# One MoE / attention / MoE block on one core: the last rows of the second expert stage normalised on DVE, its late tile list cut into pieces

### What is the reference?

```python
def _L0_ffn_ref(x, scale, centroids, up_w, down_w):       # 8 experts, dim 128, hidden 256
    xn = _rms_norm(x, scale)
    ids = jnp.argmin(_dist2(xn, centroids), axis=-1)
    out = jnp.zeros_like(x)
    for e in range(N_EXPERTS):
        h = jnp.einsum('bsd,dh->bsh', xn, up_w[e])
        a, g = jnp.split(h, 2, axis=-1)
        y = jnp.einsum('bsh,hd->bsd', a * jax.nn.silu(g), down_w[e])
        out = jnp.where((ids == e)[..., None], y, out)
    return out + x
x = L0_attn_inputs                                          # (8, 512, 128) f32
x = x + 0.5 * _L0_ffn_ref(_layernorm(x), ...)
x = x + _L0_attn_ref(_layernorm(x), ...)                    # a decaying scan over each row of 512
x = x + 0.5 * _L0_ffn_ref(_layernorm(x), ...)
return x
```

### Which lines change?

The silu table is loaded on ACT right after the last seeds are read. The rows of batches 6 and 7 are normalised on DVE instead of ACT, inside the expert stage, after `place(3)`. The residual of the last group (`x2_residual`, four small operations) moves behind the first two low parts. The late half of `list_tiles` becomes `list_late`, one seventh after each of the first seven tiles. Three more warm-up matmuls stand ahead of the last `ranks2`. The early `list_tiles` is written without its `late` branches and computes what it did.

```diff
@@ -307,6 +307,7 @@
         x2_rows_ready = sem("x2_rows_ready")
         xn_act_ready = sem("xn_act_ready")
         xn_pool_ready = sem("xn_pool_ready")
+        xn_dve_ready = sem("xn_dve_ready")
         xn_stored = sem("xn_stored")
         xn_transposed = sem("xn_transposed")
         xn_t_ready = sem("xn_t_ready")
@@ -374,8 +375,10 @@
             if f == 0:
                 engine.wait_ge(xn_act_ready, b + 1)
                 engine.wait_ge(xn_pool_ready, b + 1)
+            elif b < GROUPS2[-1][0]:
+                engine.wait_ge(xn_act_ready, B + b + 1)
             else:
-                engine.wait_ge(xn_act_ready, B + b + 1)
+                engine.wait_ge(xn_dve_ready, b - GROUPS2[-1][0] + 1)
 
         def tile_here(engine, f, j):
 
@@ -777,8 +780,6 @@
                 if 3 <= i:
                     transposed_copy(1, i - 3)
             seed_x2(n_groups - 1)
-            for b in range(*GROUPS2[-1]):
-                normalise_ffn(b)
             act.preload_act_table_set("silu_and_others")
             experts(1)
 
@@ -912,42 +913,77 @@
-            def list_tiles(late):
...
+            def list_tiles():
...
+            def list_late(part):
+
+                g0, s0, s1 = n_groups - 1, E * (n_groups - 1), n_segs
+                new = slice(n_groups, n_levels + 1)
+                if part < 7:
+                    step.after(step.n)
+                if part == 0:
+                    dve.wait_ge(ranks2_read, n_groups)
+                    step.mark(v.tensor_scalar(pad_row[:, :], offset[:, n_groups, :], float(ROW_BYTES), None, ALU.mult))
+                    step.after(step.mark(v.tensor_scalar(offset[:, n_levels, :], offset[:, n_groups, :], float(P - 1), None, ALU.add)))
+                    step.mark(v.tensor_scalar(full[:, new, :], offset[:, new, :], 1.0 / P, -(P - 1) / (2 * P), ALU.mult, ALU.add))
+                if part == 1:
+                    step.after(step.mark(v.tensor_scalar(full[:, new, :], full[:, new, :], ROUND, ROUND, ALU.add, ALU.subtract)))
+                    step.mark(v.tensor_tensor(n_new[:, g0:n_levels, :], full[:, g0 + 1:n_levels + 1, :], full[:, g0:n_levels, :],
+                                              ALU.subtract))
+                if part == 2:
+                    step.after(step.mark(v.tensor_tensor_scan(
+                        seg_start[:, s0 + 1:s1 + 1], ones_f[:, s0:s1], n_new[:, g0:n_levels, :].rearrange("p g e -> p (g e)"),
+                        seg_start[:, s0:s0 + 1], ALU.mult, ALU.add)))
+                    step.mark(v.tensor_tensor(seg_tile[:, s0:s1], full[:, g0:n_levels, :].rearrange("p g e -> p (g e)"),
+                                              seg_start[:, s0:s1], ALU.subtract))
+                if part == 3:
+                    step.after(step.mark(v.tensor_tensor(seg_step[:, s0:s1], seg_tile[:, s0:s1], seg_tile[:, s0 - 1:s1 - 1],
+                                                         ALU.subtract)))
+                    step.mark(v.scalar_tensor_tensor(started[:, s0:s1 + 1], seg_start[:, s0:s1 + 1], iota_j[:, :],
+                                                     seg_step[:, s0:s1 + 1], ALU.is_le, ALU.mult))
+                if part == 4:
+                    step.after(step.mark(v.tensor_reduce(tile_sum[:, 1:2], started[:, 0:s1 + 1], axis=AX.X, op=ALU.add)))
+                    step.mark(v.tensor_scalar(tile_b[:, 1:2], tile_sum[:, 1:2], iota_j[:, :], float(EMPTY), ALU.add, ALU.min))
+                if part == 5:
+                    v.tensor_scalar(tile_id[:, 1:2], tile_b[:, 1:2], float(TILE_BYTES), None, ALU.mult).then_inc(listed, 1)
+                    step.after(step.mark(v.tensor_scalar(tile_q[:, 1:2], tile_sum[:, 1:2], iota_j[:, :], float(EMPTY - 1),
+                                                         ALU.add, ALU.min)))
+                    step.mark(v.tensor_scalar(tile_q[:, 1:2], tile_q[:, 1:2], 1.0 / REGION, -(REGION - 1) / (2 * REGION),
+                                              ALU.mult, ALU.add))
+                if part == 6:
+                    v.tensor_scalar(exp2_i[:, 1:2], tile_q[:, 1:2], ROUND, ROUND, ALU.add, ALU.subtract).then_inc(experts_ready, 1)
+
+            def normalise_last(b):
+
+                for t in range(BT * b, BT * (b + 1)):
+                    last = v.tensor_scalar(rows_out[:, t, 0:D], x1[:, t, 0:D], m2["val"][:, 1, t:t + 1], m2["bias"][:, t:t + 1],
+                                           ALU.mult, ALU.add)
+                last.then_inc(xn_dve_ready, 1)
 
             def up_low(c):
 
@@ -1042,8 +1078,10 @@
                 x_lo(0)
                 x_lo(1)
                 if f:
+                    x2_residual(n_groups - 1)
                     place(3)
-                    list_tiles(True)
+                    for b in range(*GROUPS2[-1]):
+                        normalise_last(b)
                 for j in range(SLOT_TILES + DOWN_LAG):
                     if j < SLOT_TILES:
                         hidden(j)
@@ -1051,6 +1089,8 @@
                         y_sum(j - DOWN_LAG)
                     if j + 2 < SLOT_TILES:
                         x_lo(j + 2)
+                    if f:
+                        list_late(j)
                     if f == 0 and j >= DOWN_LAG:
                         y_moments(j - DOWN_LAG)
 
@@ -1291,7 +1331,7 @@
                 if i in (6, 8, 10):
                     place((i - 6) // 2)
                 if i == 10:
-                    list_tiles(False)
+                    list_tiles()
                 if i == 4:
                     x1_args(4)
                     x1_rows(4)
@@ -1307,7 +1347,6 @@
             x2_args(n_groups - 1)
             x2_rows(n_groups - 1)
             choose(1, *GROUPS2[-1])
-            x2_residual(n_groups - 1)
             experts(1)
 
         @block.tensor
@@ -1437,6 +1476,7 @@
                 x_t(0)
                 x_t(1)
                 if f:
+                    warm_up(ht_ps[1], 3)
                     ranks2(3)
                 warm_up(ht_ps[1], 3)
                 pe.wait_ge(up_lo_ready, UP_CHUNKS)
```

More of the change, by code:

```diff
@@ L913, in place @@
                 v.tensor_copy(pos2[:, tokens], pos[:, tokens]).then_inc(pos2_ready, 1)
-            def list_tiles(late):
[L917 to L924, removed]
+            def list_tiles():
+                s1 = E * (n_groups - 1)
+                dve.wait_ge(ranks2_read, n_groups - 1)
+                new = slice(0, n_groups)
                 step.after(step.mark(v.tensor_scalar(full[:, new, :], offset[:, new, :], 1.0 / P, -(P - 1) / (2 * P),
@@ L927, in list_tiles @@
                 step.after(step.mark(v.tensor_scalar(full[:, new, :], full[:, new, :], ROUND, ROUND, ALU.add, ALU.subtract)))
-                step.after(step.mark(v.tensor_tensor(n_new[:, g0:g1, :], full[:, g0 + 1:g1 + 1, :], full[:, g0:g1, :], ALU.subtract)))
+                step.after(step.mark(v.tensor_tensor(n_new[:, 0:n_groups - 1, :], full[:, 1:n_groups, :],
+                                                     full[:, 0:n_groups - 1, :], ALU.subtract)))
                 step.after(step.mark(v.tensor_tensor_scan(
-                    seg_start[:, s0 + 1:s1 + 1], ones_f[:, s0:s1], n_new[:, g0:g1, :].rearrange("p g e -> p (g e)"),
-                    seg_start[:, s0:s0 + 1], ALU.mult, ALU.add)))
@@ L932, in list_tiles @@
[L932 to L938, removed]
@@ L939, in list_tiles @@
-                end = s1 + 1 if late else s1
-                step.after(part)
-                step.after(step.mark(v.scalar_tensor_tensor(started[:, s0:end], seg_start[:, s0:end], iota_j[:, :], seg_step[:, s0:end],
-                                                            ALU.is_le, ALU.mult)))
-                col = slice(int(late), int(late) + 1)
-                step.after(step.mark(v.tensor_reduce(tile_sum[:, col], started[:, 0:end], axis=AX.X, op=ALU.add)))
-                step.after(step.mark(v.tensor_scalar(tile_b[:, col], tile_sum[:, col], iota_j[:, :], float(EMPTY), ALU.add, ALU.min)))
@@ L946, in list_tiles @@
-                v.tensor_scalar(tile_id[:, col], tile_b[:, col], float(TILE_BYTES), None, ALU.mult).then_inc(listed, 1)
-                step.after(step.mark(v.tensor_scalar(tile_q[:, col], tile_sum[:, col], iota_j[:, :], float(EMPTY - 1), ALU.add, ALU.min)))
-                step.after(step.mark(v.tensor_scalar(tile_q[:, col], tile_q[:, col], 1.0 / REGION, -(REGION - 1) / (2 * REGION),
-                                                     ALU.mult, ALU.add)))
-                v.tensor_scalar(exp2_i[:, col], tile_q[:, col], ROUND, ROUND, ALU.add, ALU.subtract).then_inc(experts_ready, 1)
+                    seg_start[:, 1:s1 + 1], ones_f[:, 0:s1], n_new[:, 0:n_groups - 1, :].rearrange("p g e -> p (g e)"),
@@ new lines, in list_tiles @@
+                    seg_start[:, 0:1], ALU.mult, ALU.add)))
+                step.after(step.mark(v.tensor_tensor(seg_tile[:, 0:s1], full[:, 0:n_groups - 1, :].rearrange("p g e -> p (g e)"),
+                                                     seg_start[:, 0:s1], ALU.subtract)))
```

(13 more changed lines are left out.)

### Where does the old version spend its time?

One profiled execution on the slowest core, in us unless ns is written; L12 is line 12 of the kernel. 1 busy time (PEld: TensorE's weight loads), 2 busy tenths in 40 slices (PEclk: granted clock), 3 DMA queues, 4 the chain that ended last, 5 costly groups with the idle time before them and its releaser, 6 DMA issues. The chain is left out here.

```text
span 309.5 us, 5714 instructions
## 1 busy us (share of the span) xinstructions
PE 252.8 (82%) x1349; PEld 186.5 (60%) x1349; DVE 197.3 (64%) x710; ACT 193.3 (62%) x503; POOL 153.9 (50%) x181
## 2 busy tenths in 40 slices
PE   3994078999999942675993999999975799999991
PEld 2994064877989730232442565565652589999991
DVE  4986873767777671154663489789995756556651
ACT  2469305878888730555544548757466488888880
POOL 7350027665666207777720000543646676666666
PEclk9999999999999995877998999999997589999998
DMA  6999202345335512222210000100115444521100
GB/s 188 265 321 176 51 3 58 71 73 98 87 82 96 71 57 53 53 53 46 53 28 0 0 2 1 38 32 19 48 40 146 115 143 130 142 71 45 42 27 11
DMA packets 27879, 23.49 MB, mean 76 GB/s; under 512 B 4538, under 2 KB 24137, under 8 KB 27848
## 3 DMA queue, kind: packets, MB, share of 16 engines
q1 hardware_dynamic: 23304, 13.86, 17.9%
q0 software_dynamic: 4544, 9.26, 13.1%
HBM read 13.18 MB, written 10.38 MB: 76 GB/s over the span
## 5 line engine op out<-in xcount | busy, mean ns | idle before, releaser
L504 POOL DMA_INDIRECT slot_scratch<-rows_mem,pos x32 | 32.7, 1020 | 61.7 <-DVE pos L913 47.8
L1028 DVE TENSOR_TENSOR hid<-up_ps,silu 128x256 f32<-128x256 f32 x78 | 33.1, 424 | 39.7 <-ACT silu L607 39.7
L493 POOL DMA_INDIRECT gathered<-xn_scratch,src_tok x39 | 37.0, 949 | 42.8 <-DVE src_tok L1010 22.7
L1429 PEld LDWEIGHTS y_ps<-down_half,ht 128*128 128x128 f32 x312 | 45.5, 190 | 8.5 <-issue 2.9
L1429 PE MATMUL y_ps<-down_half,ht 128*128 x312 | 48.1, 277 | 0.3
L517 POOL DMA_INDIRECT out<-rows_mem,x_xn x36 | 35.4, 982 | 17.2 <-issue 14.8
L599 ACT ACTIVATE xt_hi<-tr,cols 128x128 fp32r<-128x128 f32 x78 | 28.6, 367 | 24.0 <-PE tr L1393 23.8
L509 POOL DMA_INDIRECT x_xn<-y_scratch,pos_i x32 | 32.3, 1008 | 22.7 <-DMA y_scratch<-y_out 13.2
L1402 PE MATMUL up_ps<-up_hi,xt_hi 128*128 x78 | 38.9, 499 | 3.6 <-DVE xt_lo L1019 3.6
L607 ACT ACTIVATE silu<-up_ps 128x256 f32<-128x256 f32 x78 | 29.9, 384 | 6.4 <-PE up_ps L1404 6.4
L1019 DVE SCALAR_TENSOR_TENSOR xt_lo<-tr,cols,xt_hi 128x128 fp32r<-128x128 f32 x78 | 27.1, 349 | 9.1 <-ACT xt_hi L599 9.0
(11 more groups left out here) (245 smaller groups left out, 541.7 us busy)
## 6 DMA issues: line engine op xcount, KB each, us to landing
x_xn<-slot_scratch SPq DMA_DIRECT2D x39, 72.0 KB, 2.0
y_scratch<-y_out SPq DMA_DIRECT2D x13, 201.0 KB, 3.4
xn_scratch<-rows_mem SPq DMA_DIRECT2D x8, 260.0 KB, 7.6
x_xn<-in_L_attn_inputs SPq DMA_DIRECT2D x8, 256.0 KB, 4.4
up_raw<-in_L_ffn_up_w SPq DMA_DIRECT2D x1, 2048.0 KB, 9.2
slot_scratch<-empty_row SPq DMA_DIRECT2D x9, 72.0 KB, 7.7
gathered<-xn_scratch,src_tok POOLq DMA_INDIRECT x39, 2.8
out<-rows_mem,x_xn POOLq DMA_INDIRECT x36
```

The lines of the kernel that those rows point to most:

```text
L493: pool.indirect_dma_start(gathered[:, j % GATHER_BUFS, :], None, xn_dram, bass.IndirectOffsetOnAxis(ap=src_tok[:, j:j + 1], axis=0)).then_ ...
L504: pool.indirect_dma_start(slot_dram, bass.IndirectOffsetOnAxis(ap=pos2[:, t:t + 1], axis=0), rows_out[:, t, :], None).then_inc(scattered[g ...
L1028: v.tensor_tensor(hid[:, n % HID_BUFS, :], up_ps[n % 2][:, 0:HID], silu[:, n % 2, :], ALU.mult).then_inc(hid_ready, 1)
L1429: last = mm(y_ps[n % 2][:, 0:D], ht[:, n % HT_BUFS, c * P:(c + 1) * P], down_half[:, at], start=c == 0, stop=c == 1)
```

### How fast was the old version?

| | |
|---|---|
| time, median of 3 runs | 311.23 us (308.56 to 313.69) |
| span of the profiled execution | 309.5 us |
| PE busy | 252.8 us (82%) |
| DVE busy | 197.3 us (64%) |
| ACT busy | 193.3 us (62%) |
| POOL busy | 153.9 us (50%) |

### Faster or slower?

Faster: a run takes 1.2% less time than it did.

The changed kernel takes 307.27 us (median of 4 runs, 305.94 to 309.74) against 310.79 us for the kernel before in the same comparison (308.56 to 313.69): ratio 0.9883, 95% interval 0.984 to 0.9925. That is 3.6 us less (310.79 x 0.0117; the interval is 2.3 to 5.0 us).

A forecast was written before the change was run, and what follows sets the result against it. The prediction took a chain through ACT and DVE at the second expert stage's head as the bound, DVE alone after the change: 3.5 - 0.2 + 0.5 = 3.8 us, 311.2 - 3.8 = 307.4 us, range 304.4 to 310.4.

The forecast's parts named there:

- First product 3.5 us sooner, DVE being the limit: Head of the second expert stage: with the table loaded early, DVE limits and the first product comes at about 240.6, 3.5 us earlier.
- Eight rows on DVE at 0.21 us each, 1.7 us: Normalisations moved to DVE before the first product: 0.21 us each back to back with overlap, from a relative of 275 ns.
- The seven pieces of the list cost 0.2 us in tiles 4 and 5: Late list in DVE's first tiles: pieces land in slack of a 1.47 us tile; tiles 4 and 5 together may lose 0.2 us.
- The clock gives back 0.5 us, since TensorE's gap is gone: Granted clock, averaging 0.58 from 245 to 250: with PE's gap gone, 0 to 2 us may return; 0.5 us counted.
- The rows were charged to DVE: Last eight normalisations, ahead of the first product: counted as 1.7 us of DVE's chain after the move from ACT.
- The table load hides ahead of the first transposes: ACT before the second expert stage: the 1.28 us silu load starts at about 234.0 and ends before the stage's first transposes do.
- The late list slips and tile 15 stalls, 313 us: Strongest way to end slower: list ready only after tile 5, tile 17's load slips, pipeline stalls at tile 15; 313 us.

### Why was the prediction right, and which steps of it missed?

Times "after the one-hot" are counted from the start of DVE's last one-hot ahead of the second expert stage. The first product is DVE's `hidden` of tile 0, and tiles are counted from 0.

The main cause: DVE works in program order, and the late tile list stood as a block of 2.9 us ahead of the second expert stage's first product. Cut into pieces between the first tiles, it lies in time in which DVE would wait. With the list put back whole and everything else as changed, the kernel took 312.23 us against 311.72 us before (ratio 1.0008): the entire gain of 3.6 us was gone. With the list in pieces as the only change it took 309.5 us (ratio 0.9932, 2.1 us less). The rest comes from the head of ACT's chain, which sets the first product once the list is away. With the rows left on ACT and no extra warm-up, loading the silu table while ACT waits, together with the later residual, brought the first product from 5.91 to 4.95 us after the one-hot (ratio 0.9877 against 0.9932; the intervals just overlap). The residual has no run of its own. That the table load and not the residual brought this is argued: with the list in pieces alone DVE waited 2.52 us for ACT behind the residual.

- *First product 3.5 us sooner, DVE being the limit.* Right. Measured 3.32 us, 4.15 instead of 7.47 us after the one-hot: in DVE's stream a wait of 2.54 us for ACT and 2.93 us of list went out, 2.06 us of rows came in, -3.4 us in all, and DVE had no idle time left there. The rows took 0.4 us more than predicted, the end of the one-hot and the low parts together 0.2 us less.
- *Eight rows on DVE at 0.21 us each, 1.7 us.* Too low: they took 2.06 us, one every 0.26 us. The overlap was estimated about right (0.07 us, measured 0.08 us); the length of one was not: 0.34 us, where the multiply it was taken from lasted 0.275 us. That one does a single operation with one value per row, the rows do a multiply and an add with two; no run separates what made them longer. A size, worth 0.4 us.
- *The seven pieces of the list cost 0.2 us in tiles 4 and 5.* They cost nothing that can be seen: the products from tile 4 on are 1.47 us apart, as before. Where the clock was high, with the rows on ACT, the products of tiles 0 to 4 came 1.1 to 1.2 us apart with pieces between them.
- *The clock gives back 0.5 us, since TensorE's gap is gone.* The size was near (0.37 us more won by tile 5 than at the first product), the picture was wrong, and this is the step of the mechanism that failed. The gap was not gone but moved: TensorE ran two up products and then waited 1.80 us for the low part of tile 2, behind the rows on DVE, at a granted clock of 1.00; from 245 to 248 it was 0.50 (1.2 instead of 2.4 GHz). The Trainium skill, TensorE: Matmul & The Clock Gate, part 1, says that the gate is set by how busy the array has been recently; the traces agree as far as they go. With six warm-up matmuls in that gap the clock was 1.00 from 242.6 to 250, tile 5 came 0.69 us sooner, and the products of tiles 2 to 5 came 1.19, 1.19 and 1.35 us apart instead of 1.82, 1.82 and 1.47 us. That is one execution, in which the clock had been low from 238 to 241.5, ahead of the gap, so that the gap caused the fall is supported and not settled.
- *The rows were charged to DVE, and what they would cost if left on ACT behind the early table load was never asked.* The move was not part of the gain. With the rows back on ACT, behind the early table load, the kernel took 306.69 us (ratio 0.9829, 0.9787 to 0.9871, against 0.9883, 0.984 to 0.9925, of the changed kernel). DVE then waits 1.91 us for ACT instead of working 2.06 us, the first product comes at 4.24 us instead of 4.15 us after the last one-hot, and TensorE's gap behind it is 0.30 us, so that tile 5 comes 1.28 us sooner. The two ratios' intervals overlap, so that the move costs time is shown by the traces and not by the times.
- *The table load hides ahead of the first transposes.* Right: it ran from 236.27 to 237.55, and the transposes ended at 238.0. The Trainium skill, ScalarE: Activation LUTs, What ACT_TABLE_LOAD costs, gives about 1.28 us for the load and about 1.38 us of draining on top. The load agrees with 1.28 us here; the drain does not. With the list in pieces as the only change the last row ended on ACT at 239.22, the table was loaded from 239.24, and the next activation began at 240.54, 0.02 us after the load's end. The sum went by the 1.28 us of the trace.
- *The late list slips and tile 15 stalls, 313 us.* It did not happen. The late loads began 19.3 us after the one-hot instead of 16.9 us, later indeed, but the products kept 1.47 us through tile 15 and to tile 37.

The predicted time was 307.4 us and the measured one 307.27 us. So close an agreement is luck in part. The gain was predicted as 3.8 us and measured as 3.6 us with an interval of 2.3 to 5.0 us, and it was taken from 311.2 us, while the kernel before took 310.79 us in this comparison. The first product fell 0.2 us short, the pieces cost 0.2 us less than counted, and the 0.5 us of clock came out as 0.37 us by another course than the one predicted.

What stays open is the extra warm-up. Without it the changed kernel had the same offsets (4.14 and 11.48 us); with the rows on ACT, leaving it out took the first product from 4.24 to 4.95 us and tile 5 from 10.21 to 11.17 us. Both are one trace each, and the clock in the microseconds before the head differed between executions anyway.

### What carries over to other kernels?

Where engines run in program order, a block of small dependent operations ahead of a pipelined loop costs up to its full length once: 3.1 us of 3.1 us here where that engine was the limit throughout, 1.6 us of 2.9 us where another chain came next. Cut into pieces between iterations in which that engine waits, it cost nothing that could be seen; check only that its consumer has slack enough. Moving work from one engine to another helps only if it leaves the chain that ends last: two chains that join at the same operation must both be summed, with the work in each place in turn. Look also one iteration past the first: here the operand of tile 2 stood behind the moved work, TensorE waited 1.80 us for it, and the tiles behind that wait ran at the lower clock.

### What was not expected of the hardware?

- The clock's phase at the same point of the same program differs between executions. With the list put back whole the granted clock was 1.00 from 231 to 237, in the changed kernel 0.51 in the three microseconds from 235 to 238 ahead of its head, though both have the same instructions up to there (DVE's last one-hot began at 237.64 and 238.89). So one trace of the clock is one sample.
- The clock can stay high through idle time and fall once it is over. In the changed kernel TensorE did 0.04 us of work between 242.0 and 243.8, still at 1.00; the clock went to 0.50 at about 245, when it was busy again, and stayed there for 3 us. There the matmuls behind a short wait pay for it, here some 1.3 us by tile 5 against the kernel with the rows on ACT. In the kernel before the fall came within the idle time: TensorE stood still from 238.24 to 240.50, and the clock was 0.50 from 239 on. Its windows:

```profile
238.00:239.00 1.00, 0.23 (x2) 0.00 (x0) 0.00 (x0) 0.98 (x2) 0.96 (x1) 0.97 0.72 194
239.00:240.00 1.00, 0.00 (x0) 0.00 (x0) 0.21 (x1) 0.99 (x3) 0.01 (x1) 0.50 0.55 173
```
